# A graph attention kernel with 15 of 25 unread products taken out and the calls of all engines in a new order

## The edit

Of 25 calls of the unread products, 10 are left: 6 ahead of `a_spread` (9 before), 4 between it and `first_product(0)`, around `score_weights_last`. Behind `first_product(1)` there is none. `first_product(1)` follows `first_product(0)`, `score_terms(1)` follows `score_terms(0)`. The later calls of TensorE, and the calls of ScalarE, VectorE and GpSimd, are put in another order with none added or left out, and the loads are issued in another order. The first part of the diff of TensorE and the loads whole, of the others the start:

```diff
@@ loads
             load_w(0)
             load_xt(0)
+            sp.dma_start(W_last_t_sb, W_last_t).then_inc(s_wt, 16)
             load_w(1)
-            sp.dma_start(W_last_t_sb, W_last_t).then_inc(s_wt, 16)
             load_w(2)
+            load_xt(1)
             sp.dma_start(Wo_raw, W_out).then_inc(s_wo, 16)
-            load_xt(1)
+            load_w(3)
+            load_x(1)
             load_xt(2)
-            load_x(1)
-            load_w(3)
-            load_x(2)
             sp.dma_start(Wot_sb, W_out_t).then_inc(s_wot, 16)
             load_xt(3)
+            load_x(2)
             sp.dma_start(rows3_sb, rows3).then_inc(s_rows3, 16)
-            sp.dma_start(xr, x_rows).then_inc(s_xr, 16)
             sp.dma_start(w12_sb, w12).then_inc(s_w12, 16)
             load_x(3)
+            sp.dma_start(xr, x_rows).then_inc(s_xr, 16)
@@ GpSimd
             w_low(2)
+            w_low(3)
             wo_low(0)
-            w_low(3)
             spread_late_f2(3)
             wo_low(1)
+            wo_low(2)
             x_low(1)
+            wo_low(3)
             h_low(0, 0)
...
@@ ScalarE
             w_high(1)
+            score_weights_copy()
+            w_high(2)
+            wo_high(0)
             xw_copy(0)
-            score_weights_copy()
-            wo_high(0)
+            w_high(3)
+            scores_low(0)
+            xw_copy(1)
+            scores_low(1)
+            exp_1(0)
+            exp_1(1)
             wo_high(1)
             wo_high(2)
-            scores_low(0)
-            w_high(2)
-            exp_1(0)
-            wo_high(3)
-            scores_low(1)
-            x_high(1)
-            w_high(3)
-            exp_1(1)
-            xw_copy(1)
             pt_copy()
             xw_copy(2)
             xw_copy(3)
+            x_high(1)
             exp_1(2)
+            wo_high(3)
...
@@ VectorE
             f_copy(1)
+            spread_f2(2)
             shift_1(0)
-            spread_f2(2)
+            shift_1(1)
             softmax_1(0)
-            shift_1(1)
             scores_1(2)
...
@@ TensorE
             warm_early(1)
-            warm_early(1)
             warm_scores(1)
             warm_early(1)
             warm_early(1)
             warm_early(1)
-            warm_scores(1)
-            warm_scores(1)
             warm_early(1)
             a_spread()
             warm_scores(1)
             warm_early(1)
-            warm_scores(1)
-            warm_early(1)
-            warm_scores(1)
-            warm_early(1)
-            first_product(0)
-            warm_early(1)
             score_weights_last()
             warm_early(1)
             warm_scores(1)
-            warm_scores(1)
-            warm_early(1)
+            first_product(0)
+            first_product(1)
             score_terms(0)
-            warm_early(1)
-            warm_early(1)
+            score_terms(1)
             score_spread(0)
-            score_terms(1)
             score_spread(1)
-            first_product(1)
-            warm_scores(1)
+            first_product(2)
             score_spread(2)
-            first_product(2)
+            score_terms(2)
             att_transpose(0)
-            score_terms(2)
             first_product(3)
...
             project_high(0, 1, 1)
-            warm_y(1)
-            warm_y(1)
...
```

More of the change, by code:

```diff
@@ L357, in _ @@
             w_low(2)
+            w_low(3)
             wo_low(0)
-            w_low(3)
             spread_late_f2(3)
             wo_low(1)
+            wo_low(2)
             x_low(1)
+            wo_low(3)
             h_low(0, 0)
-            wo_low(2)
+            h_low(0, 1)
+            h_low(0, 2)
             less_max(3)
-            h_low(0, 1)
-            wo_low(3)
             x_low(2)
-            h_low(0, 2)
+            spread_late_f2(4)
             h_low(0, 3)
-            x_low(3)
-            spread_late_f2(4)
+            add_beta()
             h_low(1, 0)
@@ L375, in _ @@
             h_low(1, 2)
-            add_beta()
             h_low(1, 3)
             add_b2(0)
+            x_low(3)
             h_low(2, 0)
@@ L384, in _ @@
             add_b2(1)
+            inverse_2(0)
             h_low(3, 0)
             h_low(3, 1)
-            inverse_2(0)
             h_low(3, 2)
@@ L590, in _ @@
             xw_copy(3)
+            x_high(1)
             exp_1(2)
+            wo_high(3)
             h_exps(0, 0)
-            pt_high(2)
             h_ramp(0, 0)
             h_exps(0, 1)
+            h_exps(0, 2)
             h_ramp(0, 1)
-            h_exps(0, 2)
-            h_ramp(0, 2)
+            pt_high(2)
             h_exps(0, 3)
             h_high(0, 0)
-            h_ramp(0, 3)
+            h_ramp(0, 2)
             h_high(0, 1)
             wo_columns_high()
+            h_ramp(0, 3)
             y_high(1, 0)
             h_high(0, 2)
+            x_high(2)
             y_high(1, 1)
@@ L608, in _ @@
             exp_1(3)
-            x_high(2)
+            h_exps(1, 0)
+            h_exps(1, 1)
+            h_ramp(1, 0)
+            h_ramp(1, 1)
             x_high(3)
-            h_exps(1, 0)
-            h_ramp(1, 0)
-            h_exps(1, 1)
             pt_high(3)
-            h_ramp(1, 1)
             h_exps(1, 2)
+            h_exps(1, 3)
+            h_ramp(1, 2)
             w_copy(0, 1)
-            h_ramp(1, 2)
+            h_ramp(1, 3)
+            y_high(2, 0)
             w_copy(0, 0)
             h_high(1, 0)
-            h_exps(1, 3)
-            h_ramp(1, 3)
-            y_high(2, 0)
             h_high(1, 1)
+            h_high(1, 2)
+            y_high(2, 1)
             exp_2(0)
[L626 to L629, removed]
             h_high(1, 3)
             h_exps(2, 0)
+            pt2_copy(0)
+            exp_1(4)
             o_exps(0)
             h_exps(2, 1)
+            h_exps(2, 2)
             h_ramp(2, 0)
-            h_exps(2, 2)
+            ot_copy(0)
             h_ramp(2, 1)
-            ot_copy(0)
             pt_high(4)
-            w_copy(1, 1)
+            h_ramp(2, 2)
+            w_copy(1, 0)
+            relu(0)
             h_exps(2, 3)
-            h_ramp(2, 2)
-            relu(0)
             h_high(2, 0)
             h_high(2, 1)
-            w_copy(1, 0)
             h_ramp(2, 3)
+            w_copy(1, 1)
+            h_high(2, 2)
             y_high(3, 0)
-            h_high(2, 2)
+            h_high(2, 3)
+            exp_2(1)
             y_high(3, 1)
-            exp_2(1)
             pt2_copy(1)
+            o_exps(1)
+            w_copy(2, 1)
             h_exps(3, 0)
-            h_high(2, 3)
+            w_copy(2, 0)
             h_ramp(3, 0)
-            o_exps(1)
+            ot_copy(1)
+            h_high(3, 0)
             h_exps(3, 1)
-            w_copy(2, 1)
+            exp_2(2)
             h_ramp(3, 1)
-            w_copy(2, 0)
-            h_high(3, 0)
-            ot_copy(1)
             h_exps(3, 2)
-            exp_2(2)
+            relu(1)
             h_high(3, 1)
+            h_exps(3, 3)
             h_ramp(3, 2)
-            relu(1)
-            h_exps(3, 3)
             h_ramp(3, 3)
@@ L672, in _ @@
             o_exps(2)
-            turned_add(2)
             w_copy(3, 0)
@@ L676, in _ @@
             exp_2(3)
+            turned_add(2)
             relu(2)
+            exp_2(4)
             pt2_copy(3)
-            exp_2(4)
             pt2_copy(4)
@@ L957, in _ @@
             pt_copy()
+            f_copy(2)
             softmax_1(2)
-            f_copy(2)
-            pt_low(2)
             h_finish(0, 0)
             h_finish(0, 1)
+            pt_low(2)
             scores_1(3)
             h_finish(0, 2)
+            wo_columns_low()
+            h_finish(0, 3)
+            y_low(1, 0)
             shift_1(3)
-            h_finish(0, 3)
-            wo_columns_low()
-            y_low(1, 0)
             y_low(1, 1)
@@ L971, in _ @@
             h_finish(1, 0)
+            h_finish(1, 1)
             pt_low(3)
-            h_finish(1, 1)
             h_finish(1, 2)
+            h_finish(1, 3)
             spread_g2(0)
-            h_finish(1, 3)
+            y_low(2, 0)
             scores_2(0)
+            y_low(2, 1)
             scores_1(4)
-            y_low(2, 0)
             shift_1(4)
-            y_low(2, 1)
             sums_2(0)
+            o_finish(0)
             softmax_1(4)
             h_finish(2, 0)
-            o_finish(0)
             h_finish(2, 1)
@@ L988, in _ @@
             h_finish(2, 2)
-            spread_g2(1)
             add_out(0)
             h_finish(2, 3)
+            spread_g2(1)
             y_low(3, 0)
             scores_2(1)
-            y_low(3, 1)
             stats_1(0)
@@ L997, in _ @@
             sums_2(1)
+            y_low(3, 1)
             residual_1(0)
+            o_finish(1)
+            stats_2(0)
+            spread_g2(2)
             h_finish(3, 0)
-            o_finish(1)
-            spread_g2(2)
             scores_2(2)
+            sums_2(2)
             h_finish(3, 1)
```

(203 more changed lines are left out.)

## What the kernel has to compute

```python
def _gat_heads(x, adj, W, a):
    Wh = jnp.einsum('bnf,hfo->bhno', x, W)
    f1 = jnp.einsum('bhno,ho->bhn', Wh, a[:, :O])
    f2 = jnp.einsum('bhno,ho->bhn', Wh, a[:, O:])
    e = f1[:, :, :, None] + f2[:, :, None, :]
    e = jnp.where(e > 0, e, LEAKY_ALPHA * e)
    e = jnp.where(adj[None, None] > 0, e, NEG_INF)
    attn = jax.nn.softmax(e, axis=-1)
    return jnp.einsum('bhnm,bhmo->bhno', attn, Wh)

# x: 128 graphs x 64 nodes x 256; W_heads: 4 x 256 x 256; W_out: 1024 x 256
h = jax.nn.elu(_gat_heads(x, adj, W_heads, a_heads))
h = jnp.transpose(h, (0, 2, 1, 3)).reshape(B, N, -1)
out = jax.nn.elu(_gat_heads(h, adj, W_out[None], a_out[None])[:, 0])
ffn = jnp.maximum(out @ w1 + b1, 0.0) @ w2 + b2
y = layernorm(ffn + out) * ln_gamma + ln_beta
result = layernorm(x + y)
```

## Where the time went without the edit

| what | value |
|---|---|
| median of 3 runs | 119.32 us (118.87 to 119.55) |
| the profiled execution, its own time | 119.21 us |
| its span, slowest core | 117.4 us (eight cores 116.8 to 117.4) |
| TensorE busy | 105.5 us, 90% of the span |
| VectorE, ScalarE, GpSimd busy | 85.8, 74.6, 60.5 us |
| the chain that ended last | TensorE 64%, VectorE 23%, ScalarE 5%, issue 4% |
| mean granted TensorE clock | 0.980 |

### One profiled run, no edit

How to read it: one execution, slowest core, us unless ns; L and a number is a source line. 1 busy time by engine, 2 the same in 40 slices (tenths; PEclk the granted TensorE clock), 3 DMA queues, 4 the chain that set the end, 5 groups by cost and what they waited for, 6 DMA issues and landing times.

```text
span 117.4 us, 2198 instructions; the slowest of 8 cores (116.8 to 117.4 us)
## 1 busy us (share of the span) xinstructions
PE 105.5 (90%) x780; PEld 99.7 (85%) x780; DVE 85.8 (73%) x227; ACT 74.6 (64%) x156; POOL 60.5 (52%) x54
## 2 busy tenths in 40 slices
PE   5998999999999999999998999999999999959300
PEld 5997998999899999989998999999999997849100
DVE  2479359795895966579899439898376685997990
ACT  4231639954999938987674896775699555285000
POOL 4169036404959999856995139062736800132440
PEclk9999999999999999999999999999999999999975
DMA  2899999997000000000000000000000020000205
GB/s 50 241 264 269 305 367 299 341 307 290 22 0 0 3 0 6 0 0 0 0 6 0 0 0 0 0 6 0 3 0 0 8 92 0 0 0 1 88 0 179
DMA packets 3195, 9.23 MB, mean 79 GB/s; under 512 B 360, under 2 KB 624, under 8 KB 2800
## 3 DMA queue, kind: packets, MB, share of 16 engines
q1 hardware_dynamic: 3168, 9.08, 24.7%
q10 hardware_dynamic: 16, 0.01, 0.1%
HBM read 8.04 MB, written 1.05 MB: 77 GB/s over the span
## 4 chain that ended last, share of the span: by engine, by line
PE 64%; DVE 23%; ACT 5%; issue 4%; DVEq 0%; ACTq 0%
PE ps L1200 6%; PE ps L1206 6%; PE ps L1201 6%; PE ps L1162 5%; PE ps L1298 4%; PE ps L1181 4%; PE ps L1174 4%; PE ps L1173 4%; PE ps L1291 3%; PE ps L1276 3%; DVE e_all L787 3%; PE ps L1087 2%; DVE xr L922 2%; DVE st L877 2%; PE ps L1304 2%
## 5 line engine op out<-in xcount | busy, mean ns | idle before, releaser
L324 POOL TENSOR_TENSOR h_lo<-h_full,h_hi 128x512 fp32r<-128x512 f32 x16 | 21.8, 1372 | 13.3 <-ACT h_hi L404 13.3
L1200 PE MATMUL ps<-Wo_hi,h_hi 128*128 128x258 f32 x64 | 16.9, 291 | 0.0
L1201 PE MATMUL ps<-Wo_lo,h_hi 128*128 128x258 f32 x64 | 16.4, 283 | 0.0
L813 DVE SCALAR_TENSOR_TENSOR h_full<-h_full,ps 128x512 f32<-128x512 f32 x16 | 10.9, 683 | 4.9 <-ACT h_full L489 4.8
L484 ACT ACTIVATE h_full<-ps 128x512 f32<-128x512 f32 x16 | 9.5, 596 | 7.5 <-PE ps L1181 6.1
L1173 PE MATMUL ps<-Y_hi,W_hi 128*128 128x256 f32 x48 | 12.6, 291 | 0.0
L1206 PE MATMUL ps<-Wo_hi,h_lo 128*128 128x258 f32 x64 | 12.3, 291 | 0.0
L1200 PEld LDWEIGHTS ps<-Wo_hi,h_hi 128*128 128x128 f32 x64 | 12.1, 190 | 0.1
L1174 PE MATMUL ps<-Y_hi,W_lo 128*128 128x256 f32 x48 | 12.2, 282 | 0.0
L1201 PEld LDWEIGHTS ps<-Wo_lo,h_hi 128*128 128x128 f32 x64 | 12.1, 189 | 0.1
L489 ACT ACTIVATE h_full<-h_full,ones 128x512 f32<-128x512 f32 x16 | 11.5, 720 | 0.2
(11 more groups left out here) (149 smaller groups left out, 303.4 us busy)
## 6 DMA issues: line engine op xcount, KB each, us to landing
place_x<-in_x_nodes SPq DMA_DIRECT2D x3, 512.0 KB, 12.9
place_xT<-in_x_cols SPq DMA_DIRECT2D x4, 256.0 KB, 10.5
place_Wo<-in_W_out SPq DMA_DIRECT2D x1, 1024.0 KB, 9.6
place_Wot<-in_W_out_t SPq DMA_DIRECT2D x1, 1024.0 KB, 15.6
xr<-in_x_rows SPq DMA_DIRECT2D x1, 1024.0 KB, 18.7
place_W<-in_W SPq DMA_DIRECT2D x3, 256.0 KB, 6.5
out<-xr SPq DMA_DIRECT2D x3, 256.0 KB, 2.0
w_sb<-in_w SPq DMA_DIRECT2D x1, 512.0 KB, 19.8
```

The source lines that it names most:

```text
L324: g_.tensor_sub(h_lo[:, h], h_full[:, h], h_hi[:, h].bitcast(F32)).then_inc(h_lo_s, 1)
L813: v_.scalar_tensor_tensor(h_full[:, h], h_full[:, h], -1.0, ps[:, h], ALU.mult, ALU.max).then_inc(h_elu, 1)
L1200: mm(place, h_hi[:, h, n], Wo_hi[:, h * OT + i], start=h == 0 and i == 0, stop=False)
L1201: mm(place, h_hi[:, h, n], Wo_lo[:, h * OT + i], start=False, stop=False)
```

## Expected

TensorE was taken to bound the kernel nearly everywhere up to its last products. 3.9 us of unread calls less 0.7 us of waits gave 3.2 us, put at 2.7 for doubt about VectorE: 116.6 us, range 115.2 to 118.9 us.

## Measured

The edit saved 2.6% of the run time.

The changed kernel takes 116.12 us (median of 4 runs, 115.86 to 116.30) against 119.20 us (median of 4): a ratio of 0.9739, with a 95% interval of 0.9703 to 0.9776, so 3.1 us less. Differences in us are worked out from the ratios, which leave out one execution of 125.0 us and one of 133.0 us that stand in the medians of their kernels.

The account below looks back on a forecast made before the run.

Parts of the forecast that it names:

- TensorE bounds the kernel, and the time and its direction: Nearly everywhere up to its last products TensorE, busy 90% of the span, sets the time: 116.6 us, faster with chance 0.80.
- 3.9 us of unread calls, counted in full as gain: 15 unread calls go from TensorE's order: three ahead of a_spread (1.3 us), twelve behind it (2.6 us), in all 3.9 us.
- The first product at 8.6 instead of 9.6 us, as `a_spread` starts 1.3 us earlier: At the start, an earlier a_spread brings VectorE's score weights and xT_lo forward, so the first product begins near 8.6 us.
- TensorE 3 to 3.5 us ahead by 24 us: By 24 us, with real work in the start's waits and VectorE gaining 2 to 3 us, TensorE is 3 to 3.5 us ahead.
- the second product at once behind the first: At the start, the second product fills the wait for the score weights: 1.4 us of useful work replaces four unread calls.
- score_terms(1) in the wait for the spread: At the start, score_terms(1) fills the wait for the spread and removes VectorE's 1.35 us idle before its second copy of f.
- The new order of the later calls gives back 0.7 us in small waits: GpSimd, dense from 28 to 55 us, and the new order of later calls may give back some 0.7 us in small waits.
- the change hardly touches the last 20 us: In the last 20 us, where VectorE normalises and TensorE is not the bound, the change alters hardly anything.
- The way to the other side: 120.3 us, by waits for VectorE and GpSimd: Softmax and low parts can't come 3 us earlier, two middle chunks add waits over 1 us: 120.3 us; chance of slower 0.11.

## Looking back

### Why the prediction came out right, and which of its steps did not

The main cause, as the runs show it: the gain of 3.1 us needs both the new order and the removal. With the 15 unread calls alone taken out the kernel got 1.7 us slower (ratio 1.0139). With the new order and all 15 calls in it, it got 1.7 us faster (0.9855). With both it is at 0.9739. So in the order of before the unread products were needed, against waits and against the lower clock; in the new order they are needed far less, and their removal gives a further 1.4 us (0.9855 - 0.9739 = 0.0116, times 119.3 us). That real products now fill the waits fits the traces: `first_product(1)` and `score_terms(1)` stand where unread calls stood.

**TensorE bounds the kernel, and the time and its direction.** Forecast 116.6 us, faster; measured 116.12 us. The bound was read rightly: from 24 to 96 us TensorE is busy for 98% and more on every core, before and after, and the longest new wait, at the start, is the one for a load (up to 1.4 us). But the closeness of the number is in part luck, as two of its terms missed in opposite directions.

**3.9 us of unread calls, counted in full as gain.** Their price is right (0.43 us each at the start, 0.22 us later), but it is no gain. This term was mis-sized: in the new order, putting 13 of them back ahead of chunk 1, 3.5 us by price, moves chunk 1 by 1.38 us, and all 15 cost 1.4 us of the time.

**The first product at 8.6 instead of 9.6 us, as `a_spread` starts 1.3 us earlier.** `a_spread` did start 1.3 us earlier (3.98 against 5.26 us). But 9.6 us was the slowest core's; the mean core began its first product at 8.84 us before and 8.77 us after. On the slowest core VectorE took 1.52 us for xT_lo, on core 3 only 0.68 us. The time won went to the score weights of the last head, which now stand ahead, and on four cores to the wait for their load, up to 1.4 us on core 3. The forecast named no load's landing.

**TensorE 3 to 3.5 us ahead by 24 us.** It was 2.1 us ahead where chunk 1 begins, on the mean core (31.38 against 33.50 us). Two wins came as forecast: the second product at once behind the first, and score_terms(1) in the wait for the spread, with VectorE's 1.35 us of idle time gone. What was missing from the step is the clock: on three of eight cores TensorE ran at half of it for a part of the stretch from 8 to 20 us, and lost some of what the others kept: chunk 1 begins at 30.8 us on the mean of the five cores without a low stretch, at 32.3 us on the mean of the three with one, which had also waited longer for the load.

**The new order of the later calls gives back 0.7 us in small waits.** It went the other way. With only the later part in the new order, and the start and its unread calls as before, the kernel was 1.6 us faster than before (0.9867). In the kernel after the chunks take 0.8 us less and the last stage 0.4 us less, so that the change hardly touches the last 20 us was wrong too. The 0.4 us come with two moves, `score_spread_2(3)` ahead of the last low projection and `o_finish(3)` ahead of `gamma_1(2)`; made alone they cost 0.3 us just ahead of it and left the time as it was (0.9989). Which moves bring the gain in the chunks is open. That the two calls of `warm_y` are gone isn't the reason, since the chunks take 61.37 us with them in the new order and 61.31 us without.

**The way to the other side: 120.3 us, by waits for VectorE and GpSimd.** It is real, but it needs the orders not to fit: with the new start and the old rest the kernel took 123.4 us, with 1.9 us of waits for VectorE on the slowest core as chunk 1 begins and the clock at half for some 7 us around and behind them.

Two misses cancelled: the start gave 2.1 us where over 3 were forecast, and the rest gave over 1 us (0.8 and 0.4) where a loss of 0.7 us was forecast.

### What to carry to other kernels

Before you take out work that nobody reads, ask for each piece which wait it stands in, and put a real instruction there in the same step; taken out alone it can leave the wait, and the clock can fall behind it, as here on all eight cores. Read a start from the mean of all cores and each load's landing, not from the slowest core. Here, where the engines wait for each other all the way, the parts of the new order did not add up: the new start alone lost 3.8 us, the rest alone won 1.6 us, both together won 3.1 us.

### What the runs showed of the hardware

On the slowest core of the kernel with only the calls taken out, a wait of 1.4 us of TensorE was followed by a granted clock of 0.50 for some 10 us, although TensorE was busy again for all of that: the clock was 0.73, 0.50 and 0.75 in three stretches of 5 us with TensorE busy for 3.58, 5.00 and 5.00 us. A matmul of 256 columns then started 0.21 us behind the one before instead of 0.12 us. Cores that run the same program differed in it: three of eight had a low stretch in the start after the change, and with four unread calls more one of eight, whose longest wait ahead of it was 0.3 us. The Trainium skill, "TensorE: Matmul & The Clock Gate", section "Seeing it yourself", tells of a peak-current limiter that takes a die to 13/16 of the clock once three of its cores run dense matmuls. Here eight cores ran dense matmuls from 24 to 96 us (TensorE busy for 98% of that and more), and the granted clock was 1.00 on all of them in the profiled executions before and after, so these do not bear it out. A mean of that size does occur: in one of twelve executions of the kernel before with two calls of its last stage moved, two cores of one die had a mean granted clock of 0.81 and 0.82, the other two 0.95 and 0.96.
